# Quantised attention in 252 tiles of 128 rows, with three element passes on GpSimd

## The edit

The four heads' tiles become blocks. One block holds 8 units (an image's head each) in 128 partitions of 16 features, and their queries are laid out along 8 x 333 = 2664 columns of `q_pad`, with all other units' partitions at zero; 21 tiles of 128 columns cover a block, and 12 blocks make 252 tiles, 63 groups of four. GpSimd lays out `q_pad` in `scores_range`. In `attention_output` GpSimd makes `whole`, `pw` and `sf<-sm`, with more buffers between the engines, and VectorE takes one of the four distance passes in every group (before: in every second one). The values are multiplied the other way round, so that the output comes out by features (`o_all`, 128 x 12 x 333), and `output_projection` needs no transposes; the output's extrema are taken per block inside the loop. The loops over half the images at a time are gone, the projection of queries and keys makes 3 feature tiles per pair of images, and the last residual is done image by image on ScalarE, GpSimd and VectorE with the statistics behind it. The weights' quantisation in the first stage writes the new layouts.

The diff, cut to its core:

```diff
+UH = 8
+BLOCKS = 3 * B // 2
+RT = 21
+ROWS = 128 * RT
+RTILES = BLOCKS * RT
+GROUPS = RTILES // 4
...
+def pieces(n):
+    c, j = divmod(n, RT)
+    found = []
+    for i in range(UH):
+        first, last = max(T * i, 128 * j), min(T * i + T, 128 * j + 128)
+        if first < last:
+            found.append((c, i, first - 128 * j, last - 128 * j))
+    return found
...
 def project_qkv(nc, m, q):
-        with nc.Fori(0, B // UN) as i:
...
-                        extrema(yqk[:, :, bass.ds(T * UN * i + T * u, T)], 128, u)
+                    if u % 2:
+                        pair = u // 2
+                        dve.wait_ge(s["y"], 6 * pair + 6)
+                        extrema(yq[:, 3 * pair:3 * pair + 3, :, :].rearrange("p c k t -> p (c k) t"), 128, B + pair)
...
 def scores_range(nc, m, q):
...
-                    first, second = qk[:, b, HG:2 * HG, 0:KP], qk[:, b, HG:2 * HG, T - KP:T]
+                    first, second = kint[:, c, 0:KP], kint[:, c, T - KP:T]
...
+                    for i in range(UH):
+                        pool.tensor_scalar(qpad[:, c, T * i:T * i + T], i8[:, c % 2, 0, :], qy[:, 5:6], q["mask"][:, i:i + 1],
+                                           ALU.add, ALU.mult).then_inc(s["pad"], 1)
...
-                        mm = pe.matmul(P[0:TP, 4 * (g % 2) + r, 0:2 * KP], qk[rows, b, hg, TP * t:TP * t + TP],
-                                       pairs[rows, b % 2, hg, :, :].rearrange("p a k -> p (a k)"), start=True, stop=True)
+                        mm = pe.matmul(P[:, 4 * (g % 2) + r, 0:2 * KP], qpad[:, c, 128 * j:128 * j + 128],
+                                       pairs[:, c % 2, :, :].rearrange("p a k -> p (a k)"), start=True, stop=True)
...
 def attention_output(nc, m, q):
...
-                        dve.tensor_scalar(whole[:, :, :], up[:, :, :], qa[0:TP, 12:13], qa[0:TP, 11:12],
-                                          ALU.min, ALU.mult).then_inc(s["whole"], 1)
...
-                        dve.tensor_scalar(pw[:, :, :].bitcast(U16), whole[:, :, :], qa[0:TP, 18:19], qa[0:TP, 19:20],
-                                          ALU.mult, ALU.add).then_inc(s["pw"], 1)
...
-                        dve.tensor_scalar(sf[:, g % 2, :, :], sm[:, g % 2, :, :], LIFT, None, ALU.mult
-                                          ).then_inc(s["sf"], 1)
...
+            @block.gpsimd
+            def _(pool):
+                def whole_halvings(g):
+                    pool.wait_ge(s["up"], g + 1)
+                    if g >= 2:
+                        pool.wait_ge(s["r"], g - 1)
+                        pool.wait_ge(s["pw"], g - 1)
+                    pool.tensor_scalar(whole[:, g % 2, :, :], up[:, g % 2, :, :], qa[:, 12:13], qa[:, 11:12],
+                                       ALU.min, ALU.mult).then_inc(s["whole"], 1)
+
+                def power(g):
+                    pool.wait_ge(s["r"], g + 1)
+                    if g >= 3:
+                        pool.wait_ge(s["e"], g - 2)
+                    pool.tensor_scalar(pw[:, g % 3, :, :].bitcast(U16), whole[:, g % 2, :, :], qa[:, 18:19],
+                                       qa[:, 19:20], ALU.mult, ALU.add).then_inc(s["pw"], 1)
+
+                def lifted_quotient(g):
+                    pool.wait_ge(s["u"], g + 1)
+                    if g >= 2:
+                        pool.wait_ge(s["tr"], g - 1)
+                    pool.tensor_scalar(sf[:, g % 2, :, :], sm[:, g % 2, :, :], LIFT, None, ALU.mult).then_inc(s["sf"], 1)
+
+                for g in range(2):
+                    whole_halvings(g)
+                    power(g)
+                for g in range(N + 1):
+                    if g >= 1:
+                        lifted_quotient(g - 1)
+                    if g + 2 < N:
+                        whole_halvings(g + 2)
+                        power(g + 2)
...
-                        for hh in range(4 - g % 2):
+                    for hh in range(3):
...
+                for g in range(N + 3):
+                    if g < N:
+                        exponential(g)
+                    if g + 2 < N:
+                        halvings(g + 2)
+                    if 2 <= g < N + 2:
+                        turned(g - 2, 0)
+                        turned(g - 2, 1)
+                    if g + 2 < N:
+                        remainder(g + 2)
+                    if 1 <= g < N + 1:
+                        quotient_power(g - 1)
+                    if g + 3 < N:
+                        distances(g + 3)
...
-                                mm = pe.matmul(P[0:TP, 6 + g % 2, D1 * hh:D1 * hh + D1], pT[:, hh * NT + t, :],
-                                               vi[:, u, t, at:at + D1], start=(t == 0), stop=(t == NT - 1))
+                                mm = pe.matmul(o, q["v_all"][:, NT * b + t, head, :], pT[:, g % 2, NT * hh + t, first:last],
+                                               start=(i % 2 == 0 and at == 0 and t == 0),
+                                               stop=(i % 2 == 1 and at + last - first == T and t == NT - 1))
...
 def output_projection(nc, m, q):
...
-                step(dve.tensor_reduce(ext[0:TP, 0:1], x[:, :, :], AX.XY, ALU.min, negate=True))
-                step(dve.tensor_reduce(ext[0:TP, 1:2], x[:, :, :], AX.XY, ALU.max))
...
-                                mm = pe.transpose(turned(u)[:, k, t, 0:TP],
-                                                  xn[:, u % 2, t, H2 * k:H2 * k + H2], ident16[0:TP, 0:TP])
...
+                        pe.matmul(to, oq[:, pair % 2, half, cut], q["wpT"][:, 0, :], start=True, stop=False)
+                        mm = pe.matmul(to, oq[rows, pair % 2, 2, cut], q["wpT"][rows, 1, :], start=False, stop=True)
```

More of the change, by code:

```diff
@@ L1304, in quantize_turn @@
     pe.wait_ge(ident_ready, 3)
-    for o in range(8):
+    for o in range(6):
         pe.wait_ge(s["w"], o + 1)
@@ L1309, in quantize_turn @@
                          ident[0:H2, 0:H2]).then_inc(s["tr"], 1)
+    for o in range(6, 8):
+        pe.wait_ge(s["w"], o + 1)
+        pe.transpose(P[:, o, 0:H2], w[:, o, 0:128], ident[0:H2, 0:H2]).then_inc(s["tr"], 1)
+        for half in range(2):
+            pe.matmul(P[64 * half:64 * half + 64, o, H2:C], w[:, o, 128:C], ident[0:H2, 0:H2],
+                      start=True, stop=True).then_inc(s["tr"], 1)
 def quantize_store(act, P, z):
     s, q = z["s"], z["q"]
-    act.wait_ge(s["z"], 1)
-    for o in range(8):
+    for o in range(6):
         act.wait_ge(s["tr"], 2 * o + 2)
@@ L1318, in quantize_store @@
             src = P[0:H2, o, k * H2:(k + 1) * H2]
[L1319 to L1327, removed]
+            if o >= 4:
+                act.activation(q["wvT"][0:H2, k, H2 * (o - 4):H2 * (o - 3)], src, ACT.Copy).then_inc(s["ev"], 1)
+                continue
+            dst, at = q["wqkT"][0:H2, k, :], 128 * (o // 2)
+            if o % 2 == 0:
+                act.activation(dst[:, at:at + H2], src, ACT.Copy).then_inc(s["ev"], 1)
+                continue
+            tail = 256 + 64 * (o // 2)
+            act.activation(dst[:, at + H2:at + 128], src[:, 0:128 - H2], ACT.Copy).then_inc(s["ev"], 1)
+            act.activation(dst[:, tail:tail + 64], src[:, 128 - H2:H2], ACT.Copy).then_inc(s["ev"], 1)
+    for o in range(6, 8):
+        act.wait_ge(s["tr"], 12 + 3 * (o - 5))
+        act.activation(q["wpT"][:, :, H2 * (o - 6):H2 * (o - 5)], P[:, o, 0:C].rearrange("p (k c) -> p k c", k=2),
+                       ACT.Copy).then_inc(s["ev"], 1)
+    act.wait_ge(s["ev"], 18)
 def whole_tensor(nc, m, q, n, then):
@@ L1361, in project_qkv @@
         s = stage(nc, ctx, "pq", "one xn xtr xT dve mm y v vmm")
-        fac = sb("p_fac", [TP, UN * NT, 2])
         xn = sb("p_xn", [TP, 2, NT, C])
[L1364 to L1370, removed]
-        with nc.Fori(0, B // UN) as i:
[L1372 to L1398, removed]
-                        extrema(yqk[:, :, bass.ds(T * UN * i + T * u, T)], 128, u)
[L1400 to L1438, removed]
@@ new lines, in _, with features, evacuate @@
+                step.wait()
+            @block.gpsimd
+            def _(pool):
+                pool.memset(q["v_all"][:, :, :, :], 0.0).then_inc(s["one"], 1)
+                pool.memset(q["qpad"][:, :, UH * T:ROWS], 0.0).then_inc(s["one"], 1)
+                pool.wait_ge(s["one"], 3)
+            @block.scalar
+            def _(act):
+                def features(u):
+                    for k in range(2):
+                        act.wait_ge(s["xtr"], 6 * u + 5 + k)
+                        act.activation(xT[0:H2, u % 3, k, :], P[0:H2, k, 0:T], ACT.Copy).then_inc(s["xT"], 1)
+                def evacuate(n):
+                    pair, part = divmod(n, 6)
+                    act.wait_ge(s["mm"], n + 1)
+                    act.activation(yq[:, 3 * pair + part // 2, part % 2, :], P[:, 4 + n % 4, 0:T],
+                                   ACT.Copy).then_inc(s["y"], 1)
+                features(0)
+                for u in range(B):
+                    first = 6 * (u // 2) + 2 * (u % 2)
```

(203 more changed lines are left out.)

677 lines of the change are left out of this document (246 added, 431 removed).

## What the kernel has to compute

```
y = x @ fq_weight(w_qkv).T + b_qkv
y, _ = fq_act(y)                          # 8 bits, one range for the whole tensor
q, k, v = ...                             # [8, 12, 333, 16] each
attn = einsum('bhnd,bhmd->bhnm', q, k) * attn_scale
attn, s_attn = fq_act(attn)               # needs the least and greatest score of all
attn = int_log_softmax(attn, s_attn)
o = einsum('bhnm,bhmd->bhnd', attn, v)
o, _ = fq_act(o)
o = o @ fq_weight(w_proj).T + b_proj
o, _ = fq_act(o)

def int_log_softmax(x, scale):
    x_int = x / scale - max;  x0_int = floor(-0.6931 / scale)
    x_int = maximum(x_int, 30 * x0_int)
    q = floor(x_int / x0_int);  r = x_int - x0_int * q
    z = r * (r + b_int) + c_int
    exp_int = clip(floor(z * exp2(30 - q)), 0, None)
    sm = round(exp_sum / exp_int)
    qlog = log2(sm), rounded to the nearer power of two in steps of 1.5x
    return where(qlog >= 16, 0, exp2(-qlog))
```

## The kernel as it stood

| what | before |
|---|---|
| time, median of 3 runs | 1611.92 us (1611.47 to 1625.28) |
| the profiled execution, its time and its span | 1621.04 us, 1619.0 us |
| PE busy | 919.6 us (57%) |
| VectorE (DVE) busy | 951.8 us (59%) |
| ScalarE (ACT) busy | 717.0 us (44%) |
| GpSimd (POOL) busy | 96.6 us (6%) |
| mean of one pass `whole`, `pw`, `sf<-sm` on VectorE, 111x1332 | 615, 617, 494 ns |
| mean of one `o_all` eviction on VectorE, 111x64 | 273 ns |
| mean granted TensorE clock | 0.667 |

### Profiler output for the unedited kernel

How to read it: one execution, slowest core, us unless ns; L and a number is a source line. 1 busy time by engine, 2 the same in 40 slices (tenths; PEclk the granted TensorE clock), 3 DMA queues, 4 the chain that set the end, 5 groups by cost and what they waited for, 6 DMA issues and landing times. The chain is left out here.

```text
span 1619.0 us, 20191 instructions
## 1 busy us (share of the span) xinstructions
PE 919.6 (57%) x6380; PEld 634.5 (39%) x6380; DVE 951.8 (59%) x3040; ACT 717.0 (44%) x1264; POOL 96.6 (6%) x140
## 2 busy tenths in 40 slices
PE   0076878799999958812220444443444443315978
PEld 0044546674434346601100334332333443314866
DVE  3145343331111146649996999996999998772111
ACT  0030212231000003347755999995999995101222
POOL 6500000000211100011100000000000000000000
PEclk9996978655979759855555555555555555555989
DMA  8103000000999500000000000000000000004430
GB/s 289 35 0 137 39 0 0 1 1 5 413 410 412 233 2 1 0 1 1 1 1 0 1 1 1 1 1 2 1 1 1 1 1 1 1 0 97 106 77 23
DMA packets 32628, 92.99 MB, mean 57 GB/s; under 512 B 5955, under 2 KB 18301, under 8 KB 28430
## 3 DMA queue, kind: packets, MB, share of 16 engines
q1 hardware_dynamic: 22142, 60.70, 10.7%
q10 hardware_dynamic: 6800, 29.49, 4.5%
q0 software_dynamic: 3584, 1.56, 0.5%
HBM read 89.29 MB, written 2.05 MB: 56 GB/s over the span
## 5 line engine op out<-in xcount | busy, mean ns | idle before, releaser
L1620 PE MATMUL psum<-qk_int 32*111 32x333 f16 x288 | 38.3, 516 | 277.8 <-DVE w L1699 149.3
L1722 DVE SCALAR_TENSOR_TENSOR e<-e,qa,pw 111x333 f32<-111x333 f32 x288 | 145.1, 557 | 3.6 <-ACT e L1810 3.6
L1802 ACT ACTIVATE w<-psum,shc,qa 111x333 uint16<-111x333 f32 x252 | 137.3, 618 | 14.5 <-PE psum L1620 14.5
L1821 ACT ACTIVATE sm<-e,lsum 111x333 uint16<-111x333 f32 x288 | 141.3, 563 | 2.4
L1620 PEld LDWEIGHTS psum<-qk_int 32*111 32x111 f16 x288 | 14.5, 163 | 289.9 <-issue 259.9
L1810 ACT ACTIVATE e<-r,qa 111x1332 f32<-111x1332 uint16 x72 | 101.2, 1406 | 11.8 <-DVE r L1711 11.8
L1541 PE MATMUL psum<-k_pairs,qk_all 32*111 32x334 f16 x288 | 38.1, 514 | 114.6 <-DVE smin L1526 81.4
L1855 PE MATMUL psum<-ident,sf 111*111 111x111 f16 x864 | 97.4, 302 | 9.2 <-DVE sf L1740 9.2
L1869 PE MATMUL psum<-v_int,pT 111*111 111x16 f16 x864 | 92.8, 243 | 16.5 <-DVE pT L1749 16.5
L1869 PEld LDWEIGHTS psum<-v_int,pT 111*111 111x111 f16 x864 | 86.0, 209 | 36.1 <-DVE pT L1749 18.2
L1815 ACT ACTIVATE e<-e 111x1332 f32<-111x1332 f32 x72 | 93.4, 1298 | 0.0
(11 more groups left out here) (336 smaller groups left out, 2156.8 us busy)
## 6 DMA issues: line engine op xcount, KB each, us to landing
w1a<-in_w SPq DMA_DIRECT2D x20, 1152.0 KB
w2a<-in_w ACTq DMA_DIRECT2D x16, 1152.0 KB
w1c<-in_w SPq DMA_DIRECT2D x12, 1152.0 KB, 10.6
w2c<-in_w ACTq DMA_DIRECT2D x9, 1152.0 KB, 18.3
r_w<-in_W SPq DMA_DIRECT2D x16, 576.0 KB
w2a<-in_w SPq DMA_DIRECT2D x4, 1152.0 KB
w2c<-in_w SPq DMA_DIRECT2D x3, 1152.0 KB, 12.2
out<-r_out SPq DMA_DIRECT2D x8, 249.8 KB
```

The lines of the kernel that those rows point to most:

```text
L1620: mm = pe.matmul(P[0:TP, bank + r, 0:T], qi[32 * r:32 * r + 32, u, g, TP * t:TP * t + TP], qi[32 * r:32 * r + 32, u, HG + g, 0:T], start=T ...
L1722: ins = dve.scalar_tensor_tensor(out=e[:, g % 2, hh, :], in0=e[:, g % 2, hh, :], scalar=qa[0:TP, 16:17], in1=pw[:, hh, :], op0=ALU.add, op ...
L1802: ins = act.activation(w[:, g % 2, hh, :], P[0:TP, hh, 0:T], ACT.Identity, bias=shc[:, 4 * g + hh:4 * g + hh + 1], scale=qa[0:TP, 4:5])
L1821: ins = act.activation(sm[:, g % 2, hh, :], e[:, g % 2, hh, :], ACT.Exp, scale=-1.0, bias=lsum[:, g % 2, hh:hh + 1])
```

## Forecast, written ahead of the run

VectorE and ScalarE together were taken to bound the quantised softmax loop, 6.93 us a group. Gains of 45 us in the loop, 16 in the range pass and 45 in the projections led to 1506 us, range 1432 to 1578 us.

## On the chip

The kernel now needs 16.9% more time.

The changed kernel takes 1892.54 us (median of 10 runs, 1886.33 to 1921.83); the kernel before, timed beside it, 1618.66 us (1611.06 to 1633.25). The ratio is 1.169 (95% interval 1.163 to 1.175): slower by 17%.

The account below looks back on a forecast made before the run.

Parts of the forecast that it names:

- the price of GpSimd's passes: Softmax loop: three passes of 1332 elements on GpSimd cost 4.2 us a group, 8.3 us at the two-input price.
- The sum around that price: Softmax loop: GpSimd's 4.2 us plus VectorE's two-input 3.1 us, taken as 7.2 us a group, 454 us for 63 groups.
- The exclusion of the engines: Softmax loop: VectorE's two-input passes, some 3.1 us a group, cannot run together with GpSimd's passes.
- The losing case: Softmax loop: GpSimd at 2.1 ns an element, held off by VectorE's two-input passes; 11.4 us a group, 1769 us; chance 8%.
- VectorE's and ScalarE's loads: Softmax loop, a group: VectorE loses 1.7 us and needs about 4.9 us; ScalarE loses 0.31 us and needs 6.1 us.
- The other gains: Outside the softmax loop: 16 us from 9 of 72 fewer range-pass groups, an estimated 45 us in the projections.

## Looking back

### Why the prediction was wrong

- **The main cause.** The change moved three element passes over 1332 elements a partition from VectorE to GpSimd: the multiple (minimum then times), the power of two (times then plus) and the lifted quotient (one multiplication alone). With VectorE out of the way GpSimd takes 4.86 us for the minimum-times pass and 3.55 us for the lone multiplication, while the times-plus pass takes 1.45. Alone the three make 9.86 us a group of the softmax loop, where before the whole group took 6.93. With the three passes back on VectorE and all else as changed the kernel took 1524.96 us in place of 1892.54 (0.934 of the kernel before in place of 1.169); with all three on GpSimd in times-plus form it took 1577.43 us (0.967).
- **The step that failed** was the price of GpSimd's passes: the prediction put them at half of the 2.1 ns an element of a two-input addition, 4.2 us a group, with 8.3 us as the worst. The times-plus pass does cost 1.09 ns an element, near that half. But the other two cost 3.65 and 2.67 ns, above the two-input pass. Both bounds were taken from one row of another operation; the forms of the three passes, which the diff shows, were not priced apart. The Trainium skill, GPSIMD Engine Reference, "Engine selection", calls GpSimd's one-input operations roughly line-rate beside VectorE. The trace does not bear that out: on VectorE the three passes took 0.62, 0.62 and 0.49 us, on GpSimd 4.86, 1.45 and 3.55, so that even times-plus took 2.3 times as long, and the measurement decides.
- **The sum around that price was nearly right.** In times-plus form GpSimd's share is 4.35 us a group, close to the 4.2 us assumed. Then a group took 7.64 us in the mean and the loop 497.9 us, where 7.2 and 454 us were forecast; some 17 us of this loop lie at its start and end, outside the steady groups. But even 7.2 us a group would have been a loss against the passes left on VectorE: there the prediction's own numbers give 4.9 + 1.7 = 6.6 us, a sum that it did not make, and 6.93 us was measured.
- **The exclusion of the engines was real.** The prediction counted VectorE's two-input passes as unable to run beside GpSimd's and put that into its 7.2 us. In the changed kernel an exponential pass takes 3.33 us while GpSimd multiplies, 0.56 us otherwise; with a one-input accumulating pass in its place (the multiplication with the power of two left out) the kernel took 1819.61 us. So this is a second cause and not the main one: lifting it from the exponentials alone gives back 73 of the 274 us over the kernel before. The Trainium skill, SBUF — State Buffer, "Who interferes with whom", says that a VectorE instruction with two SBUF inputs contends with a GpSimd instruction that reads SBUF, and calls the shared ports an exclusive lock. The trace agrees, with 3.33 us. The Trainium skill counts VectorE's fast one-input passes in there as well, except the accumulating form. The trace agrees there too, with halvings of 2.87 us in place of 0.62 and the accumulating pass at 0.56. The prediction had left these one-input passes out.
- **The losing case was named and priced too low.** The prediction gave 8% to a rival in which GpSimd keeps 2.1 ns an element and is held off by VectorE's two-input passes too: 11.4 us a group and 1769 us. The measured 12.71 us has more of GpSimd's own time (9.86 for 8.3) and slightly less of waits and holding (about 2.9 for 3.1).
- **VectorE's and ScalarE's loads were about right, and did not decide.** With the three passes back on VectorE, a group took 6.93 us in the mean and VectorE was busy 278 of 280 us, 0.3 us above the predicted 4.9 + 1.7; ScalarE's 6.2 us a group was near the predicted 6.1. A group was thus as long as before, and the loop shortened only by its nine fewer groups.
- **The other gains came to 45 us in the profiled executions, where 61 were forecast.** The projections gave 40 of the 45 forecast us, the score range pass 5 of 16: it lost 9 of 72 groups as counted, but VectorE now waited 0.37 us for ScalarE before every second group, 11.4 us in all.
- **A half-idle GpSimd gave no gain either.** With only the minimum-times pass back on VectorE the kernel took 1668.27 us, 1.023 of before: GpSimd idled for 3.67 of 9.10 us, while VectorE, held up by GpSimd's passes, was busy throughout.

### What to carry to other kernels

Before moving a pass to GpSimd, price it by a row of the same pair of operations: here 1332 uint16 elements cost 1.45 us as times-plus, 3.55 us as one multiplication and 4.86 us as minimum-times. Then add GpSimd's time to VectorE's passes over SBUF instead of laying them side by side, for here a group was nearly their sum (9.10 us measured for 4.4 + 5.0 with two passes on GpSimd). Last, compare with leaving the passes where they are: here even the cheap form on GpSimd ended 52 us behind VectorE alone (1577.43 against 1524.96 us). An engine that shows idle time is no free help where its passes hold off the engine that it is to relieve.

### What the runs showed of the hardware that was not expected

- GpSimd's element passes differ 3.3-fold by operation alone (4.86 and 1.45 us, same sizes, same types, columns as scalars in both).
- In the residual, its subtract-times pass over 576 elements (int8 to f32) takes 2.28 us, 4.0 ns an element, beside VectorE's two-input additions; in the score range pass, plus-times over 333 elements (int8 to f16) takes 0.60 us, 1.8 ns an element, in a shorter instruction.
- VectorE's passes that read PSUM and its accumulating one-input pass over f32 ran beside GpSimd at their usual 0.5 to 0.6 us; its two-input f32 pass (3.33 us) and its uint16 pass from SBUF to SBUF (2.87 us) were held and ended within 0.4 us of GpSimd's instruction.
